# Rounded high parts of queries and keys written by ScalarE instead of VectorE in the feed-forward stages of a decoder kernel

## The edit

In the 32 ffn items ScalarE reads the projection bank four times: twice into `QK`, as before, and twice more into the two halves of `W[:, 0]`, with the rounding done on the write. Ahead of the second pair it waits for the windows of earlier items to have been stored, a wait that VectorE's cast had. VectorE's cast is dropped for these items, and the bank is released by `high_ready` in place of `qk_taken`.

```diff
-            tokens_bank.until(qk_taken.sem, qk_taken.at(g))
+            taken_by = high_ready if U.kind == "ffn" else qk_taken
+            tokens_bank.until(taken_by.sem, taken_by.at(g))
...
+        def wait_for_parts(eng, g):
+
+            alone = units[g].kind != "ctx" or units[g - 1].kind != "ctx"
+            if g and alone:
+                eng.wait_ge(windows_stored.sem(g - 1), windows_stored.at(g - 1))
+            if g >= 2 and not (alone and units[g].kind == units[g - 1].kind):
+                eng.wait_ge(windows_stored.sem(g - 2), windows_stored.at(g - 2))
...
             i.then_inc(qk_taken.sem, 1)
+            if U.kind == "ffn":
+                wait_for_parts(act, g)
+                act.activation(W[:, 0, 0:T], X[:, 0:T], func, bias=U.bq[:])
+                act.activation(W[:, 0, T:2 * T], X[:, T:2 * T], func, bias=U.bk[:]).then_inc(high_ready.sem, 1)
             yield
...
             dve.wait_ge(qk_taken.sem, qk_taken.at(g))
-            alone = U.kind != "ctx" or units[g - 1].kind != "ctx"
-            if g and alone:
-                dve.wait_ge(windows_stored.sem(g - 1), windows_stored.at(g - 1))
-            if g >= 2 and not (alone and U.kind == units[g - 1].kind):
-                dve.wait_ge(windows_stored.sem(g - 2), windows_stored.at(g - 2))
+            if U.kind != "ffn":
+                wait_for_parts(dve, g)
...
-            dve.tensor_copy(W3[:, 0, 0:n], QK[:, 0:n]).then_inc(high_ready.sem, 1)
+            if U.kind != "ffn":
+                dve.tensor_copy(W3[:, 0, 0:n], QK[:, 0:n]).then_inc(high_ready.sem, 1)
```

## What the kernel has to compute

```python
for l in range(L):                                   # L = 2
    h = _ln(x, ln1_w[l], ln1_b[l])
    q = (h @ wq[l] + bq[l]).reshape(B, T, H, hd)      # H = 16 heads of hd = 8
    k = (h @ wk[l] + bk[l]).reshape(B, T, H, hd)
    att = softmax(where(causal, q . k * hd ** -0.5, -inf))
    x = x + (att . v) @ wo[l] + bo[l]
    x = x + moe(_ln(x, ln2_w[l], ln2_b[l]))
```

## Where the time went without the edit

| | us |
|---|---|
| median of three runs | 1342.07 |
| profiled execution | 1345.65 |
| its span | 1343.9 |
| TensorE busy (PE) | 1222.5 (91%) |
| VectorE busy (DVE) | 925.8 (69%) |
| ScalarE busy (ACT) | 802.8 (60%) |
| GpSimd busy (POOL) | 684.0 (51%) |

### Profiler output for the unedited kernel

One profiled execution on the slowest core, in us unless ns is written; L12 is line 12 of the kernel. 1 busy time (PEld: TensorE's weight loads), 2 busy tenths in 40 slices (PEclk: granted clock), 3 DMA queues, 4 the chain that ended last, 5 costly groups with the idle time before them and its releaser, 6 DMA issues.

```text
span 1343.9 us, 30591 instructions
## 1 busy us (share of the span) xinstructions
PE 1222.5 (91%) x9884; PEld 991.1 (74%) x9884; DVE 925.8 (69%) x2791; ACT 802.8 (60%) x1629; POOL 684.0 (51%) x1233
## 2 busy tenths in 40 slices
PE   2999999998887789999999999898899999989997
PEld 1777777776665467777777899787777777769896
DVE  5788999987777778888995321123788888645553
ACT  3577777765665356666666655554566666665553
POOL 4355555564322146777777410221567776445554
PEclk9899999986889889999998999999999999999999
DMA  4687777424665545445542677778665566345774
GB/s 113 175 232 233 219 223 203 131 67 132 167 164 150 133 112 124 131 131 134 136 127 62 190 226 220 219 223 216 176 149 148 147 154 159 105 120 173 208 210 119
DMA packets 212707, 216.94 MB, mean 161 GB/s; under 512 B 46403, under 2 KB 163395, under 8 KB 212548
## 3 DMA queue, kind: packets, MB, share of 16 engines
q1 hardware_dynamic: 197712, 199.52, 54.7%
q0 software_dynamic: 4096, 8.40, 2.5%
q10 hardware_dynamic: 10740, 7.06, 1.7%
HBM read 126.90 MB, written 85.46 MB: 158 GB/s over the span
## 4 chain that ended last, share of the span: by engine, by line
PE 62%; DVE 15%; issue 7%; SPq 6%; ACT 3%; POOL 3%; DMA 2%; ACTq 1%; DVEq 0%; POOLq 0%
PE scores L620 6%; PE weights L674 5%; PE values L710 4%; PE scores L1827 4%; PE weights L679 4%; PE weights L1843 4%; DVE negmax L1015 4%; PE values L717 3%; PE weights L1572 3%; PE scores L629 3%; PE tokens L649 2%; PE scores L1556 2%; PE tokens L563 2%; PE tokens L582 2%; PE mixed L729 2%
## 5 line engine op out<-in xcount | busy, mean ns | idle before, releaser
L1171 POOL TENSOR_SCALAR_AFFINE_SELECT probs<-probs 128x256 f32<-128x256 f32 (+1 forms) x576 | 279.8, 491 | 228.4 <-ACT probs L860 225.9
L860 ACT ACTIVATE probs<-weights 128x512 f32<-128x512 f32 x448 | 264.7, 597 | 119.7 <-PE weights L674 87.8
L1015 DVE TENSOR_REDUCE negmax<-scores 128x4 f32<-128x512 f32 x384 | 261.1, 685 | 80.5 <-PE scores L620 70.9
L620 PE MATMUL scores<-keys,queries 128*128 128x512 f32 (+1 forms) x384 | 184.7, 484 | 5.1 <-issue 2.2
L860 ACT ACTIVATE probs<-weights,keybias 128x512 f32<-128x512 f32 x192 | 131.3, 688 | 65.5 <-PE weights L674 48.4
L674 PE MATMUL weights<-queries,keys 104*128 104x256 f32 x768 | 158.2, 289 | 1.0 <-issue 0.6
L674 PEld LDWEIGHTS weights<-queries,keys 104*128 104x128 f32 x768 | 139.3, 194 | 22.0 <-issue 3.6
L1019 DVE TENSOR_REDUCE negmax<-scores 128x2 f32<-128x512 f32 (+1 forms) x192 | 130.8, 685 | 29.9 <-PE scores L626 20.3
L679 PEld LDWEIGHTS weights<-queries,keys 104*128 104x128 f32 x768 | 114.4, 195 | 11.0 <-ACT probs L860 1.1
L679 PE MATMUL weights<-queries,keys 104*128 104x128 f32 x768 | 109.9, 267 | 0.7 <-ACT probs L860 0.7
L710 PE MATMUL values<-probs,v 128*32 128x256 f32 x1536 | 105.2, 392 | 2.3 <-POOL probs L1171 2.3
(11 more groups left out here) (283 smaller groups left out, 2790.1 us busy)
## 6 DMA issues: line engine op xcount, KB each, us to landing
windows<-parts SPq DMA_DIRECT2D x192, 192.0 KB
queries<-windows SPq DMA_DIRECT2D x64, 384.0 KB
hidden_room<-in_m_w SPq DMA_DIRECT2D x78, 256.0 KB, 3.1
out_room<-in_m_w SPq DMA_DIRECT2D x78, 256.0 KB, 3.0
keys<-windows SPq DMA_DIRECT2D x192, 96.0 KB
routed_rows<-zeros SPq DMA_DIRECT2D x64, 256.0 KB, 3.6
windows<-parts SPq DMA_DIRECT2D x64, 120.0 KB
expert_rows<-probs ACTq DMA_DIRECT2D x46, 128.0 KB
```

The costliest lines, as they stand in the source:

```text
L620: i = pe.matmul(bank[:], queries[0:rows, s, t * P:(t + 1) * P], keys[0:rows, s::S4, half * P:(half + 1) * P], start=True, stop=True)
L860: act.activation(probs[:, n % RING], weight_banks[n % 2][:], ACT.Exp, scale=SCALE, **bias).then_inc(exp_done.sem, 1)
L1015: i = dve.tensor_reduce(most[:, part, s, :], bank[:].rearrange("p (a k) -> p a k", k=P), AX.X, ALU.max, negate=True)
L1171: pool.affine_select(out=block, in_=block, compare_op=ALU.is_ge, fill=0.0, base=0, pattern=[[0, heads], [1, P]], channel_multiplier=-1).th ...
```

## Timing with the edit

The edit cost 1.5% of the run time.

The changed kernel took 1359.08 us (median of five runs, 1350.18 to 1367.58) against 1340.15 us for the kernel before (median of five runs, 1337.97 to 1342.77). The ratio is 1.0148, with a 95% interval of 1.0112 to 1.0184: it is about 1.5% slower, clear of the spread. Timed again later it took 1356.05 us against 1341.07, ratio 1.0118 (1.0083 to 1.0153).

A forecast was written before the change was run, and what follows sets the result against it. VectorE's chain of waits was taken to limit most of a first-stage item, TensorE to pace the second. From 1342.1 us it took 2.7 us of saved cast and nothing else, rounded up to 1340 us, range 1331 to 1349 us.

The forecast's parts named there:

- ScalarE can absorb most of the 24 us: ScalarE's queue: exponentials come about 0.76 us later per item, 24 us in all, mostly absorbed, as it is busy 146.67 of 230 us.
- VectorE bounds the first stage, so part of its 13.3 us comes back: First feed-forward attention stage: of the 0.417 us cast dropped per item, 0.4 is kept in 16 items, 2.7 us gained.
- The delay passes through GpSimd to TensorE, but only in part of the items: GpSimd's masks and indirect DMAs pass 0.76 us to TensorE's values matmul in some first-stage items, eating what VectorE won.
- The way to the other side: Delay reaches TensorE in all 16 first-stage items and half the second's, half made up: 1351 us; slower by over 0.5%: 0.17.
- Next to nothing in the second layer: Second feed-forward attention stage: TensorE, busy 171.63 of 180 us, sets the pace, so the dropped cast gains next to nothing.
- The later release of the bank should cost nothing: Projection bank, released later than before: this, like the wait for the windows, was expected to cost nothing.

## Review

### Why the prediction was wrong

**The main cause.** The two added activations stand in ScalarE's queue directly ahead of two exponentials of another item, and delay them by 0.71 us. GpSimd masks those exponentials in order with its indirect DMAs and copies, and TensorE's values matmuls wait for the masks. With two activations of the same size added to the kernel before at this place, reading a constant tile and writing a spare one, and nothing else changed, it took 1369.4 us against 1341.1 (ratio 1.0228, interval 1.0167 to 1.0290). With the cast dropped and no activation added it took 1341.0 us (this kernel writes only the high parts on ScalarE; its low parts are meaningless numbers). So ScalarE's time at this place costs, and the dropped cast gives nothing by itself; both together gave 1359.1 and, measured again, 1356.1 us.

**"ScalarE can absorb most of the 24 us": the step that failed.** The prediction counted 24 us of delayed exponentials and put them at nothing in its sum (1342.1 less 2.7 us), apart from keeping less of the cast. It gave as reason that ScalarE is busy only 147 of 230 us. But ScalarE's free time lay before and behind, where it waited for TensorE (0.71 us ahead of the projection), and not between the projection and the exponentials. Idle time elsewhere in the stage did not help an instruction in front of those. The activations alone cost 28 us, and the change 15 to 19 us.

**"VectorE bounds the first stage, so part of its 13.3 us comes back": failed too, by 2.7 us.** The prediction kept 0.4 of the cast in the 16 items of the first layer. It was worth nothing: the cast dropped alone left the kernel at a ratio of 0.9997 (0.9975 to 1.0019), with a period in the first layer of 17.57 us in place of 17.30. VectorE was busy 202 of 230 us and held most of the chain of waits in the item that was read, yet at the place of the cast it was ahead of TensorE: without the cast it waited 0.64 us for scores, where it had been idle for 0.31. Its subtraction then stood beside GpSimd's indirect DMA, which took 1.23 us in place of 0.99.

The Trainium skill (Perfetto Trace Analysis, Optimizing Scalar/DVE Operations) says that if VectorE is saturated, moving work to ScalarE may make sense. Here the cast could be taken from an engine that was 88% busy in that stage, for no gain at all.

**"The delay passes through GpSimd to TensorE, but only in part of the items": right in the mechanism, wrong in how often and how large.** Between 470 and 700 us TensorE's matmuls waited 13 times for masks at the values of the later keys, 13.1 us in all, against 5 times and 1.8 us before. The last ten items of the first layer all had such a wait; the two that start at 493.89 and 509.64 us had none, and the periods there did not grow. The delay also grew on its way, from 0.71 us at the exponentials to 1.03 us at the values matmul, since the mask collided with VectorE's earlier subtraction (0.94 us in place of 0.62). The period over five of those items rose by 1.17 us, from 17.30 to 18.47. The way to the other side that the prediction named, 1351 us, was this one, with too small a delay per item: 0.38 us, as half of each delay was to be made up.

**"Next to nothing in the second layer": right for what the cast saves, wrong for what the activations cost.** With the cast dropped alone the period stayed at 15.93 us, but in the changed kernel it rose to 16.34, 0.41 per item, which the sum had at nothing. With ScalarE's activations added and the cast kept it was 17.21 us; whether the dropped cast makes this difference was not isolated.

**"The later release of the bank should cost nothing": not contradicted.** When the two added activations of the changed kernel were moved behind one exponential, so that the bank was held longer still, the periods fell to 17.81 and 16.09 us, and with the bank released as before the added activations alone cost 28 us.

**What stays open.** The changed kernel with its two added activations moved behind one exponential had shorter periods in its trace and yet a median of 1355.69 us, no less than the changed kernel timed beside it (1356.05). So undoing the delay of the first exponential was not shown to give the time back. From the first item's start to the last one's, the traces give 7.8 us more for the first layer (426.84 to 687.61 us before, 424.56 to 693.15 after) and 2.8 us more for the second (877.98 to 1150.08 us before, 880.48 to 1155.35 after); a second trace of the changed kernel gives 7.0 and 2.7. That is about 10 us of the 15 to 19 between the medians. Between the layers the traced execution took 190.37 us before and 187.33 after, so the rest is not seen there, and the traced execution before was itself 4 to 6 us longer than its median. Longer executions of the changed kernel mostly had a lower mean clock (1350.2 us at 0.957, 1367.6 us at 0.939, but also 1352.8 and 1358.8 us both at 0.955), and none of the long ones has a trace.

### What to carry to other kernels

An engine's free time is worth something only where it lies in the queue: before work is moved to an idle engine, look at what stands directly behind the new place and who waits for it. Putting the new work behind that took 0.66 us of the 1.17 off the period here, but nothing off the median, so it has to be measured too. The chain of waits over one item does not say that each instruction on it can be taken away for gain: look whether the next one on that engine would start earlier or would wait for another engine. And where VectorE and GpSimd work at the same time, moving one instruction by 0.3 us changes how long its neighbours take (an indirect DMA of 1.23 us in place of 0.99).

### What the runs showed of the hardware

- VectorE's subtraction with two SBUF inputs and GpSimd's mask: the one that starts second is lengthened. With the mask 0.04 us ahead the subtraction took 1.13 us in place of 0.68 and the mask its 0.62; with the subtraction 0.06 us ahead the mask took 1.11 us in place of 0.64 and the subtraction its 0.68. The Trainium skill (SBUF — State Buffer, SBUF: two separate sides) has the first to start keep the shared ports for the whole instruction and the other blocked; these two rows agree.
- GpSimd's instruction of an indirect DMA took 0.99 us with the subtraction starting 0.03 us behind it, and 1.23 or 1.44 us with the subtraction 0.31 or 0.12 us ahead of it.
- In the rows shown, the lengthened GpSimd instruction ended a fixed time behind the end of the subtraction, however long the two overlapped: masks of 0.94 and 1.11 us 0.49 us behind it, indirect DMAs of 1.23, 1.24 and 1.44 us 0.86 to 0.87 us behind it. For the mask that is less than its 0.62 us, so a part of it had not been held up.
- An activation of 128x256 with a PSUM source lasts 0.47 to 0.49 us in the profile, but the next starts 0.35 to 0.38 us behind it, so two of them hold back the next work by 0.71 us. With an SBUF source they lasted 0.50 to 0.51 us and held it back by 0.80 us.
